# Two attention blocks and a gated layer on one core: the cross-attention stage in another order

### What is the reference?

```python
# B=2 sequences of 512 rows, D=128; context: 154 rows of 96 per sequence
out = attention(x, ctx, 16 heads of 8) @ Wo + bo           # block 0
x = x + out + mlp(layernorm(out))
n = layernorm(x)                                            # block 1, 16 heads of 64
x = softmax(q(n) @ k(n).T / 8) @ v(n) @ Wo1 + bo1 + x       # "self"
n = layernorm(x)
x = softmax(q(n) @ k(ctx).T / 8) @ v(ctx) @ Wo2 + bo2 + x   # "cross"
n = layernorm(x)
a, gate = split(n @ Wp + bp)
x = (a * gelu(gate)) @ Wf + bf + x
```

### What does the change do?

It reorders work; only the first zero products grow in number (two to four). Quad 0's keys are formed behind pair 14, its first three scores stand ahead of the last pair's values; the second weight product moves behind them. The output projection of sequence 1 of the self stage and that of sequence 0 of the cross stage, of 64 instructions each, become four pieces of 16, each with its own bank and residual. The low features of sequence 1 of the cross stage stay in quad 3, the norm for the gated layer moves from quad 6 to quads 6 and 7; turns and keys go ahead of quad 4's scores. ScalarE, VectorE and GpSimd follow.

```diff
             pe.wait_ge(warm_set, 1)
-            hold(2, DEN)
+            hold(4, DEN)
...
+            def piece_out(n, b, t):
...
+                u = claim3(("o", n, b, t), o_read[n], pieces_before(n) + t + 1)[:, 0, 0:D]
+                for j in range(PAIRS):
+                    ins = pe.matmul(u, AT[:, j, (TB * b + t) * P:(TB * b + t + 1) * P], Wo[:, j, :],
+                                    start=(j == 0), stop=(j == PAIRS - 1))
                 ins.then_inc(o_done[n], 1)
...
             def self_attention():       # TensorE
...
-                    if g >= 14:
-                        weight_products(g - 14)
+                    if g == 14:
+                        weight_products(0)
                     if g == 15:
-                        key_features(0)
+                        open_three()
+                        scores_q(0, 0)
+                        scores_q(0, 1)
+                        scores_q(0, 2)
...
+                    if g == 14:
+                        key_features(0)
 
             def cross_attention():      # TensorE
 
-                open_three()
-                for c in range(QUADS):
+                scores_q(0, 3)
+                denominators(NPAIR - 1)
+                weight_products(1)
+                key_features(1)
+                for c in range(1, QUADS):
+                    if c == 4:
+                        turn_q(c - 1, 0, 1)
+                        key_features(c + 1)
                     scores_q(c, 0)
                     scores_q(c, 1)
-                    if c == 0:
-                        denominators(NPAIR - 1)
+                    if c >= 2:
+                        weigh_q(c - 2)
+                    if c == 7:
+                        turn3(3, 0)
+                    if c != 4:
+                        turn_q(c - 1, 0, 1)
+                        if c + 1 < QUADS:
+                            key_features(c + 1)
                     if c == 1:
                         spread_inverse(1, 0)
+                    if c == 2:
+                        piece_out(1, 1, 0)
+                    if c == 6:
+                        piece_out(2, 0, 2)
+                    scores_q(c, 2)
+                    turn_q(c - 1, 2)
+                    if c == 1:
                         spread_inverse(1, 1)
-                    if c >= 2:
-                        weigh_q(c - 2)
-                    if c >= 1:
-                        turn_q(c - 1, 0, 1)
-                    if c + 1 < QUADS:
-                        key_features(c + 1)
-                    scores_q(c, 2)
-                    if c >= 1:
-                        turn_q(c - 1, 2)
+                    if c == 2:
+                        piece_out(1, 1, 1)
                     if c == 3:
                         turn3(2, 1)
+                    if c == 5:
+                        piece_out(2, 0, 0)
                     if c == 6:
-                        turn3(3, 0)
+                        piece_out(2, 0, 3)
                     scores_q(c, 3)
-                    if c >= 1:
-                        turn_q(c - 1, 3, 4)
+                    turn_q(c - 1, 3, 4)
...
                     if c == 2:
-                        attention_out(1, 1)
+                        piece_out(1, 1, 2)
+                        piece_out(1, 1, 3)
                     if c == 5:
-                        attention_out(2, 0)
+                        piece_out(2, 0, 1)
...
             def cross_attention():      # ScalarE
 
-                for c in range(QUADS):
-                    exponentials_q(c, 0)
+                exponentials_q(0, 0)
+                exponentials_q(0, 1)
+                exponentials_q(0, 2)
+                weighted(NPAIR - 1)
+                exponentials_q(0, 3)
+                inverse_guess(1)
+                weight_products(1)
+                key_features(1)
+                for c in range(1, QUADS):
                     if c == 3:
                         root(2, 1)
-                    if c == 6:
-                        root(3, 0)
+                    if c == 4:
+                        key_features(c + 1)
+                    exponentials_q(c, 0)
                     exponentials_q(c, 1)
...
             def cross_attention():      # VectorE
 
-                for c in range(QUADS):
-                    if c == 3:
-                        residual(1, 1)
-                    if c == 6:
-                        residual(2, 0)
+                maxima_q(0, 0)
+                maxima_q(0, 1)
+                maxima_q(0, 2)
+                inverse_q(0, 0)
+                inverse_q(0, 1)
+                maxima_q(0, 3)
+                inverse_q(0, 2)
+                inverse(1)
+                inverse_split(1)
+                key_features(1)
+                for c in range(1, QUADS):
...
+                    if c == 6:
+                        residual_piece(2, 0, 3)
+                    if c == 7:
+                        trailing_features(3, 0)
                     maxima_q(c, 3)
                     if c == 3:
                         trailing_features(2, 1)
-                    if c == 6:
-                        trailing_features(3, 0)
...
```

More of the change, by code:

```diff
@@ L121, in build @@
         GELU = PTflat[:, 0:4 * N].rearrange("p (k n) -> p k n", k=4), PTflat[:, 2464:2464 + 4 * N].rearrange("p (k n) -> p k n", k=4)
-        GX = [Rflat[:, 1536 * k:1536 * k + 8 * S].rearrange("p (w v n) -> p w v n", w=2, v=2) for k in range(4)]
+        GX = [Rflat[:, 1536 * k:1536 * k + 8 * S].rearrange("p (w v n) -> p w v n", w=2, v=2) for k in (3, 2, 0, 1)]
         nmax = maxw[:, 0, 1, 0:32].rearrange("p (a t k) -> p a t k", a=2, t=TB)
@@ L309, in heads_of, with pieces_before @@
             return c // (QUADS // B), 4 * (c % (QUADS // B))
+        def pieces_before(n):
+            return 1 if n == 1 else 0
         def rows_of(b, half=None):
@@ L822, in spread_inverse, with attention_out @@
                 ins.then_inc(spread_done, 1)
-            def attention_out(n, b):
+            def attention_out():
+                loaded("wo1")
+                pe.wait_ge(norm_done, 4)
+                u = claim_half(("o", 1, 0), o_read[1], 1, True)
+                for t in range(TB):
+                    for j in range(PAIRS):
+                        ins = pe.matmul(u[:, t * P:(t + 1) * P], AT[:, j, t * P:(t + 1) * P], Wo[:, j, :],
+                                        start=(j == 0), stop=(j == PAIRS - 1))
+                ins.then_inc(o_done[1], 1)
+            def piece_out(n, b, t):
                 loaded("wo1" if n == 1 else "wo2")
@@ L852, in weight_products @@
                     loaded("wqT", "wkT")
-                u = claim(("wqk", k), wqk_set, k + 1)
+                u = (claim if k == 0 else claim3)(("wqk", k), wqk_set, k + 1)
                 for i in range(4):
@@ L864, in key_features @@
                 pe.wait_ge(wqk_set, first // 8 + 1)
-                u = claim(("g", c), g_lo, c + 1) if c == 0 else claim3(("g", c), g_lo, c + 1)
+                u = (claim if c == 0 else claim3)(("g", c), g_lo, c + 1)
                 for k in range(4):
@@ L1035, in side_behind @@
                 if g == 12:
-                    attention_out(1, 0)
+                    attention_out()
                 if g == 13:
@@ L1158, in _ @@
             load("wf", wf, a["wf"].rearrange("(m p) d -> p m d", p=P))
-            sp.wait_ge(o_done[1], B)
+            sp.wait_ge(o_done[1], 1 + TB)
             load("wo2", Wo[:, :, :], a["wo2"].rearrange("(j p) d -> p j d", p=P))
@@ L1349, in _ @@
                     normal(2, 1, X)
-                if c == 6:
-                    normal(3, 0, X)
                 for qt in range(TB):
                     scale_q(c, qt)
-                    if c == 3 and qt == 1:
+                    if c == 6 and qt == 1:
+                        normal(3, 0, X)
+                    if c == 4 and qt == 1:
                         pool.wait_ge(xc_done[2], 2)
                         add_bias(2, "bo2", 1)
-                    if c == 6 and qt == 1:
+                    if c == 7 and qt == 1:
                         pool.wait_ge(xc_done[3], 1)
@@ L1576, in self_attention @@
                         leading(g + 2)
-                    if g >= 14:
-                        weight_products(g - 14)
-                    if g == 15:
+                    if g == 14:
+                        weight_products(0)
                         key_features(0)
@@ L1601, in self_attention, with cross_attention @@
                         scale_features(2, 0)
+            def cross_attention():
+                exponentials_q(0, 0)
+                exponentials_q(0, 1)
+                exponentials_q(0, 2)
                 weighted(NPAIR - 1)
-            def cross_attention():
-                for c in range(QUADS):
-                    exponentials_q(c, 0)
+                exponentials_q(0, 3)
[3 more added lines that the diff above has]
+                for c in range(1, QUADS):
                     if c == 3:
```

(78 more changed lines are left out.)

### What did one profiled run look like?

The page is one execution under the profiler, slowest core; times in us unless marked ns, Lnnn a source line. Parts: engine busy times, 40 slices in busy tenths (PEclk is TensorE's granted clock), DMA queues, the critical chain, the costliest instruction groups (busy, mean ns, idle before and its releaser), DMA issues.

```text
span 445.1 us, 7007 instructions
## 1 busy us (share of the span) xinstructions
PE 418.0 (94%) x2648; PEld 272.5 (61%) x2648; DVE 271.7 (61%) x496; ACT 243.8 (55%) x515; POOL 227.7 (51%) x245
## 2 busy tenths in 40 slices
PE   7999999999999999999999999996899699968997
PEld 3654664566555656655556665554678577755697
DVE  1766836586884587477656738416874666475464
ACT  2855465565557366465546506556652768266443
POOL 5588101047884799344666537773441845386010
PEclk9999999999999999999999999999799999999999
DMA  8700000000000100000001010001001000000001
GB/s 237 240 1 2 1 1 0 1 0 1 1 0 1 37 1 0 1 0 1 1 1 47 1 36 2 1 13 57 2 0 49 1 0 3 0 1 1 1 1 47
DMA packets 8144, 8.88 MB, mean 20 GB/s; under 512 B 560, under 2 KB 6384, under 8 KB 8112
## 3 DMA queue, kind: packets, MB, share of 16 engines
q1 hardware_dynamic: 8112, 8.45, 6.1%
HBM read 7.92 MB, written 0.52 MB: 19 GB/s over the span
## 4 chain that ended last, share of the span: by engine, by line
PE 76%; DVE 12%; ACT 8%; issue 1%; DMA 1%; SPq 0%
PE PV L798 12%; PE ST L769 10%; PE ST L388 7%; PE M L746 5%; ACT PT L1538 5%; PE M L837 3%; PE ST L771 3%; DVE maxw L1937 2%; PE ST L722 2%; PE ST L724 2%; PE ST L837 2%; PE M L939 2%; PE DEN L812 2%; DVE xl L1873 1%; PE M L911 1%
## 5 line engine op out<-in xcount | busy, mean ns | idle before, releaser
L1896 DVE TENSOR_REDUCE maxw<-M 128x1 f32<-128x512 f32 x128 | 83.7, 688 | 32.8 <-PE M L746 32.5
L1494 ACT ACTIVATE PT<-ST 128x1024 f32<-128x1024 f32 x64 | 65.5, 1026 | 23.9 <-PE ST L771 23.9
L1324 POOL TENSOR_TENSOR psums<-psums,PT 128x1024 f32<-128x1024 f32 x32 | 76.4, 2386 | 2.5
L1320 POOL TENSOR_TENSOR psums<-PT 128x1024 f32<-128x1024 f32 x16 | 38.2, 2388 | 73.9 <-ACT PT L1494 73.7
L769 PE MATMUL ST<-R 64*128 64x512 f32 x384 | 74.1, 413 | 0.2 <-ACT PT L1494 0.2
L1343 POOL TENSOR_TENSOR PT<-PT,maxw 128x512 f32<-128x512 f32 x32 | 34.3, 1072 | 55.1 <-DVE maxw L1944 54.9
L798 PE MATMUL PV<-PT,V 128*64 128x512 f32 x256 | 58.7, 599 | 0.0
L746 PE MATMUL M<-R 64*128 64x512 f32 x128 | 54.6, 438 | 0.1
L769 PEld LDWEIGHTS ST<-R 64*128 64x128 f32 x384 | 42.4, 185 | 13.3 <-ACT PT L1494 8.9
L1538 ACT ACTIVATE PT<-ST,maxw 128x154 f32<-128x154 f32 x92 | 34.5, 400 | 25.5 <-DVE maxw L1937 25.5
L798 PEld LDWEIGHTS PV<-PT,V 128*64 128x64 f32 x256 | 16.9, 136 | 35.2 <-issue 35.1
(11 more groups left out here) (301 smaller groups left out, 883.6 us busy)
## 6 DMA issues: line engine op xcount, KB each, us to landing
Wo<-in_wo SPq DMA_DIRECT2D x2, 512.0 KB, 6.3
xnT<-in_xT SPq DMA_DIRECT2D x2, 256.0 KB, 3.6
psums<-in_sel SPq DMA_DIRECT2D x1, 512.0 KB, 6.8
X<-in_x SPq DMA_DIRECT2D x1, 512.0 KB, 8.1
w<-in_w SPq DMA_DIRECT2D x2, 256.0 KB, 8.2
PT<-in_wq SPq DMA_DIRECT2D x1, 512.0 KB, 8.9
PT<-in_wk SPq DMA_DIRECT2D x1, 512.0 KB, 8.7
PT<-in_wv SPq DMA_DIRECT2D x1, 512.0 KB, 7.8
```

The source lines that it names most:

```text
L1320: ins = pool.tensor_tensor(u, p[:, 0], p[:, 1], ALU.add)
L1324: ins = pool.tensor_tensor(u, u, p[:, c], ALU.add)
L1494: act.activation(PT1[:, g % 2, c], bank(("st", g, c))[:, :, :], ACT.Exp, scale=HD ** -0.5).then_inc(att.exp, 1)
L1896: dve.tensor_reduce(maxw[:, g % 2, 0, at:at + 1], take()[:, :], AX, ALU.max, negate=True).then_inc(m_free, 1)
```

### How fast was the old version?

| | us |
|---|---|
| median of 3 runs (lowest, highest) | 446.75 (445.36, 447.47) |
| the profiled execution: its time / its span | 446.88 / 445.1 |
| TensorE busy | 418.0 (94%) |
| VectorE busy | 271.7 (61%) |
| ScalarE busy | 243.8 (55%) |
| GpSimd busy | 227.7 (51%) |
| mean granted TensorE clock | 0.992 |

### What did the forecast say?

Bound by TensorE's waits and slow clock in the cross stage; gains of 3.0, 2.0, 1.5, 1.4 and 1.0 us minus 1.5 make 7.4, so 446.75 to 439.4 us, 435 to 446 in 8 of 10.

### Faster or slower?

New time over old: 0.9908, so faster.

The changed kernel takes 442.7 us in the median of four executions (441.08 to 443.16), the kernel before, beside it, 447.11. The ratio is 0.9908, with a 95% interval of 0.9886 to 0.993: some 4 us faster. The profiled execution took 442.98 us, its span is 441.2 us (before 445.1).

What follows compares the result with a forecast made beforehand.

Steps and rivals of the forecast that it cites:

- The bound: Cross stage, from 298 us on: TensorE is the busy engine, and only the time in which it waits can be won.
- The start: At the kernel's start: two more zero products close the gap ahead of the first eight product halves, worth 1.0 us.
- The norms and the projections in pieces: Cross stage: scores between projection pieces keep ScalarE and VectorE fed behind 7 us of projection; norms start earlier against their use.
- two waits for normalised rows: Cross stage: TensorE's two waits of 1.5 us for the normalised rows both go, worth 3.0 us.
- wait for the features' low half: Cross stage: of TensorE's 2.8 us, some 2.0 go, filled by turns and keys put ahead of quad 4.
- waits for the last copies: Cross stage: of 3.2 us for VectorE's copies of turned weights, some 1.5 go, as features' low half moves to quad 7.
- Crowding of the three banks: Projection pieces crowd the three banks, a charge of minus 1.5 us.
- Quad 0 under the last values: Start of the cross stage: saves the exponentials' waits, but second weight product, copy, keys and halves follow with nothing beside them.
- the wait of 2.4 us: Cross stage: TensorE's wait for the keys of the next quad stays at 2.4 us.
- a faster clock: Cross stage, 8 us stretch at granted clock 0.57 behind the waits: half of the slow clock's cost is won, 1.4 us.

### Why the forecast had the direction and most of the waits, and missed 3 us

The forecast was 439.4 us, 7.4 us faster; measured is 442.7 beside 447.11, 4.4 us faster. The main cause of the gain is that TensorE waits less in the cross stage, 12.8 us instead of 17.0, and starts 1.4 us earlier; the main cause of the missing 3 us is that quad 0's new place costs 1.2 to 1.9 us instead of winning 1.4, and that the clock fell a second time (1.6 us in the trace, 2.0 in the medians); a charge of 1.5 us that the forecast made for crowding did not come up, and makes part of that good.

**The bound: right.** The forecast said that TensorE is the busy engine of the cross stage and that only its waits and its slow stretch are to be won. The two traces differ by just these and the start: 1.4 us at the start and 4.2 of waits, less 1.6 for a second slow stretch, make 4.0, and the spans differ by 3.9.

**The start: right, the size too low.** Two more zero products were to win 1.0 us by closing the gap ahead of the first products. In the trace the first eight product halves took 4.50 instead of 5.59 us and the next step began 1.38 us earlier, which holds up to the last self pairs; in five other traces with four zero products it began 1.8 to 2.1 us earlier. With two zero products put back, that time was lost again there (1.5 us), yet the median stayed at 443.1 us, because the slow stretch behind quad 0 was about half as long in that kernel's trace.

**The norms and the projections in pieces: right, the sizes mixed.** The two waits for normalised rows (3.0 us) were to go: one of 1.1 is left. The wait for the features' low half (2.8) was to shrink by 2.0: it is gone, but a wait of 1.8 for VectorE's copy behind that same low half stands in its place. The waits for the last copies went from 3.2 to 1.9, forecast 1.7. With the gated layer's norm put back one quad earlier, on top of whole projections, the kernel took 0.95 us more (444.1 against 443.15); its trace shows 2.9 us lost ahead of quad 5's values, of which 1.8 stay to the end. Whole projections alone took 1.8 us more in the trace, though not in the median (443.15). A part of the move's gain has a cause that the forecast did not see: GpSimd's bias moved out of the way of VectorE's low half (last section).

**Crowding of the three banks: wrong, no cost shows.** The forecast took 1.5 us off, because pieces of projections claim more banks. TensorE's waits for the exponentials, which free the banks, are 3.2 us before and 2.8 after, and 0.3 for another reader of a bank is new.

**Quad 0 under the last values: the step that failed.** Quad 0's first scores were moved ahead of the last self pair's values, and the second weight product behind them. The forecast saw the chain (second weight product, its copy, keys, their halves) but took the wait of 2.4 us as unchanged, and credited 1.4 us of a faster clock. The wait grew to 3.8 us and the slow stretch did not shrink (6.9 us against 6.8, worked out from the granted clock of the stretches). VectorE's timeline of the changed kernel shows what the chain ended on:

```profile
304.48 0.69 DVE L1947 TENSOR_TENSOR work<-DEN,work 128x512 f32<-128x512 f32 x1 [2.72 <-ACT work L1538]
305.21 0.69 DVE L1949 SCALAR_TENSOR_TENSOR work<-work 128x512 f32<-128x512 f32 x1
305.93 0.43 DVE L1953 CAST recw<-work 128x512 fp32r<-128x512 f32 x1
306.39 0.75 DVE L1954 SCALAR_TENSOR_TENSOR recw<-recw,cols,work 128x512 fp32r<-128x512 f32 x1
307.06 0.79 DVE L1967 SCALAR_TENSOR_TENSOR R<-M,R 128x616 fp32r<-128x616 f32 x1
```

The keys' high half was ready at 305.98 (ScalarE's 0.67 from 305.31), but in VectorE's new order the cast and split of the inverse (0.43 and 0.75) stand ahead of the low half; before, they stood behind it. The low half began at 307.06, so by this trace it could have begun some 1.1 us earlier (an estimate), most of the 1.4 that the wait grew. With quad 0 put back on all engines, the wait was 2.4 us again and the kernel 1.9 us faster than the changed one, 440.84 us; its trace wins 1.2 of that between pair 14 and quad 0's values. How the loss divides between the split and the copy of the second weight product (1.06 us on ScalarE) was not tried by itself.

**The second fall of the clock: not in the forecast.** The trace of the kernel before (mean clock 0.992) has one slow stretch, behind quad 0. That of the changed kernel (0.988, as in three of its four executions) has a second, from about 402.6 to 406.1 us, behind a wait of 1.9 us for VectorE's last copy of quad 6. The forecast treated the slow clock as a stretch to shorten, not as something that a wait elsewhere can bring on. With four products in that wait, which let the values begin no earlier, the stretch ran at full clock and the kernel took 440.69 us, 2.0 less, of which its trace shows 1.6 there. With eight products in the wait behind quad 0, the first stretch ran at full clock and it took 440.62, 2.1 less; its trace shows 1.8 there, and no second fall. So the price of each fall is shown in the traces. What is open is why the second one came, and the length of the wait alone does not decide it: the same wait of 1.87 us at that place brought a fall in the traces of the changed kernel, of that with two zero products and of that with quad 0 put back, and none with whole projections or with eight products in the wait behind quad 0. In its trace the kernel before waits 1.24 us at that place, 2.0 us one quad earlier and 2.8 us ahead of quad 4, and kept its clock behind all three. It is also not a matter of the changed kernel alone: 8 of 17 executions of the kernel before have 0.988 or 0.989, and where they lost it no trace shows. So the forecast's own miss of 3.3 us is not divided to the tenth.

On this, the Trainium skill (TensorE: Matmul & The Clock Gate, "Part 1: The HAM clock gate (the "warmup" mystery)") says that the throttled clock is the default, and that activity releases it. The traces agree in this: products that nobody reads kept the granted clock at 1.00 in a stretch where it had been 0.52.

### What carries over to other kernels?

Price a move by the engine that ends the wait, and read the whole order of that engine: here 1.2 us of VectorE work that nobody was waiting for yet stood ahead of the operation that TensorE waited for. On a kernel bound by TensorE, a wait of a few us can have a second price in the clock behind it, nearly as large as the wait (here 1.6 us behind a wait of 1.9); a few products with no use in that wait tell it apart from the wait itself. And read medians beside the granted clock of each execution and beside the trace: here two kernels with medians of 442.7 and 443.15 us differed by 1.8 us in the traces where both ran at full clock.

### What did the runs show of the hardware?

**The clock falls at different distances behind a wait, and for different times.** It is at half in the 6.8 us from some 309.4 us on before, 2.2 us after the wait of 2.4 us had ended and at the end of a second one of 1.15; in the changed kernel for about 6.9 us, from within the wait of 3.8 us on; with two zero products, where the same wait stood 1.5 us later, for about 3.5 us, from 1 us behind its end. What a step of 0.004 of the mean clock goes with in the span differs between kernels: 1.8 to 2 us with quad 0's wait filled (437.3 and 439.1 at 1.0 and 0.996) and with whole projections (439.4 and 441.4 at 0.996 and 0.992), but some 1 us in the kernel before (medians of 444.7 at 0.992 and 445.65 below it).

**VectorE's operation on two SBUF operands waits out GpSimd's.** The features' low half (xnT minus xh, both in SBUF) took 1.83 us before and 0.69 after, of the same shape. VectorE's and GpSimd's timelines of the kernel before:

```profile
353.08 1.83 DVE L1873 TENSOR_TENSOR xl<-xnT,xh 128x512 fp32r<-128x512 f32 x1 [0.61 <-ACT xnT L1475]
```

```profile
352.68 1.69 POOL L1285 TENSOR_TENSOR X<-X,rows 128x128 f32<-128x128 f32 x4
```

GpSimd's four adds end at 354.37, and the operation ends 0.54 us later. In the changed kernel GpSimd adds that bias a quad later and does nothing meanwhile:

```profile
351.24 0.69 DVE L1909 TENSOR_TENSOR xl<-xnT,xh 128x512 fp32r<-128x512 f32 x1 [0.50 <-ACT xnT L1505]
```

With the gated layer's norm and bias back in quad 6, its low half took 1.85 us again, over GpSimd's adds of 1.70, against 0.70 in the changed kernel. There it began at 399.13, just ahead of a GpSimd multiplication at 399.24, and it was GpSimd's that stretched: 1.49 us, where others of its shape take 1.04. The Trainium skill (SBUF — State Buffer, "SBUF: two separate sides") says that the port pair which VectorE shares with GpSimd is "an exclusive lock, not a bandwidth split", also for an operation with two SBUF inputs beside a GpSimd operation that reads SBUF; these rows agree.
